# Cross attention in fp32: a new order of the opening (x of batch 0 alone, half of two weights, merges by two heads, filler products)

## Chip, cores and metric

One Trainium2 chip, one of its cores. The time is device microseconds of one execution of the kernel; lower is better.

## What is computed

Cross attention with a residual and a layer norm, all in float32. x has 8 batches of 100 rows of 128; the context has 8 batches of 1444 rows of 128; there are 16 heads of 64.

```python
qh = (x @ W_qs).reshape(B, 100, 16, 64)
kh = (ctx @ W_ks).reshape(B, 1444, 16, 64)
vh = (ctx @ W_vs).reshape(B, 1444, 16, 64)
attn = softmax(einsum('bqhd,bkhd->bhqk', qh, kh) / 8)
out = einsum('bhqk,bkhd->bqhd', attn, vh).reshape(B, 100, 1024) @ fc_w + fc_b
y = out + x
return (y - mean(y)) * rsqrt(var(y) + 1e-5) * ln_g + ln_b
```

## The kernel before, in words

**Merged weights.** The kernel never projects the context. For each head it merges the query and key weights to A (128 x 128, with the scale 1/8), and the value and output weights to M. The scores of a head are then (x A) ctx^T, and the output is the sum over heads of (attn ctx) M. TensorE makes the merges: `transpose_w` brings half a weight (four pairs of heads, names `("wqT", n)`, `("wkT", n)`, `("wvT", n)`) to the layout that `merge` reads, and an entry `("A", n)` or `("M", n)` is one bank with four heads (one of the halves of 64 rows each). ScalarE (the entries in `BY_ACT`) or VectorE copies the bank to SBUF.

**Tiles.** The 1600 rows of a batch (16 heads by 100 queries) are 13 tiles of 128. For each tile three chunks of scores are made, of 512, 512 and 420 keys (`scores`, L525 to L527: each operand is cut into a high part in a reduced format and the rest, and three products make one). VectorE takes the maximum of each chunk (L866) and of the tile (L870), ScalarE the exponential with its sum (L754, L759). TensorE transposes the weights (L649, L651), ScalarE and VectorE cut them into high and low (L836, L991), and for a group of three or four tiles `product` multiplies them with the context (L715 to L719). The groups of tiles lag by one: the product of the tiles 0 to 2 is made from tile 3 on. The sum of a group is divided (`attend`), projected with M (`project_out`) and normalised.

**Order of the work.** Each engine's order is written out by hand. TensorE runs ahead by one tile: in the step of tile t it makes, chunk by chunk, the scores of tile t+1 and the transposes of tile t. In batch 0 the list `early` stands ahead of the tiles: transposes of weights and of x, merges, the query projection `("q", 0)` of the first four heads, the context's transposes, and the scores of tile 0. `LATE` gives one more entry after each chunk of the tiles 0 to 2. From tile 3 on, `SIDES` gives entries at the end of a tile's step: the next context's transposes, and the queries of the batches 1 to 7 (`("Q", n)`, 16 products for the batches 1 to 3 and 16 for 4 to 7), made from transposes of x (`("X", 0)`, `("X", 1)`). A Q product's high and low half go to one of three slots of `stage` (two for the second set), and SyncE stores each half to memory, L399; ScalarE waits for the store before it fills a slot again (L771). The stage lies over the memory of `wT` and `fc_in`, from which M is merged. SyncE reloads a block of four heads of queries for the next batch when its last tile of the batch before has been scored (L412). Block 1 is first needed by the scores of tile 3, which TensorE makes in the step of tile 2. GpSimd cuts the context (L484, L489) and A (L498, L501).

**The opening loads.** SyncE issues half of the query weights (L372), all of x (L373), the other half (L374), fc_w and three rows (L375, L377), and later the value weights (L380). ScalarE issues half of the key weights (L748), the context (L364, L367) and the other half (L750). A warm-up of `WARM_UP` = 6 products of zeros runs on TensorE meanwhile (L614). In the listing, one fp32 product is two records of the profile.

Of the kernel before, what the change touches and what calls it, by code (L numbers as in the profile page):

```python
# [25 lines left out]
P = 128  # L26
HEADS = 16
WARM_UP = 6
# [36 lines left out]
def cross_attention(nc, x, ctx, w_q, w_k, w_v, fc_w, fc_b, ln_g, ln_b, out):  # L65
# [60 lines left out]
    def step_entries(kind, t):  # L126
# [17 lines left out]
    plain = [e for e in early + list(LATE.values()) if e[0] not in ("s", "q", "ctxT", "X")]  # L144

# [35 lines left out]
    with ExitStack() as stack:  # L181
# [71 lines left out]
        x_loaded, wv_loaded = sem("x_loaded"), sem("wv_loaded")  # L253
# [41 lines left out]
        def read_out(e, b):  # L295
# [67 lines left out]
        def load_ctx(sp, b):  # L363
            sp.dma_start(ctx_in[:, 0:FULL, :],  # L364
                         ctx[b, 0:P * FULL, :].rearrange("(p s) d -> p s d", s=FULL)).then_inc(ctx_loaded, 16)
            for copy in range(3):
                sp.dma_start(ctx_in[REST * copy:REST * copy + REST, FULL, :], ctx[b, P * FULL:K, :])\  # L367
                  .then_inc(ctx_loaded, 16)

        @block.sync  # L370
        def _(sp):
            sp.dma_start(w_in[:, 0:WHALF], w_q[:, 0:WHALF]).then_inc(wq_loaded[0], 16)  # L372
            sp.dma_start(x_in[:, :, :], x.rearrange("b q d -> q b d")).then_inc(x_loaded, 16)  # L373
            sp.dma_start(w_in[:, WHALF:], w_q[:, WHALF:]).then_inc(wq_loaded[1], 16)  # L374
            sp.dma_start(fc_in[:, :, :], fc_w.rearrange("(n p) d -> p n d", p=P)).then_inc(fc_loaded, 16)  # L375
# [40 lines left out]
            LOADS = {2: 0, 5: 1, 8: 2, 11: 3}  # L416
            FIRST_LOADS = {7: 0, 9: 1, 11: 2}
            CTX_STEP = 3

            def body(b, kind):  # L420
                for t in range(TILES):
                    if t == CTX_STEP and kind != LAST:
                        sp.wait_ge(ctx_lo_done, b * CHUNKS + CHUNKS)
                        sp.wait_ge(ctxT_ready, b * CHUNKS + CHUNKS)
                        load_ctx(sp, b + 1)
# [5 lines left out]
                    if (kind, t) == (1, 0):  # L431
                        load_queries(b, QBLOCKS - 1, 1)
                    if kind != LAST and t in (FIRST_LOADS if kind == 0 else LOADS):
                        load_queries(b + 1, (FIRST_LOADS if kind == 0 else LOADS)[t],
# [636 lines left out]
```

## Time and profile before

| | us |
|---|---|
| median of 3 runs (lowest, highest) | 648.97 (647.09, 649.53) |
| the profiled execution | 647.52 |
| its span, from first to last instruction | 645.8 |
| TensorE busy in the span | 629.0 (97%) |
| VectorE busy | 486.0 (75%) |
| ScalarE busy | 439.4 (68%) |
| GpSimd busy | 74.0 (11%) |

PE is TensorE's products, PEld its weight loads, which overlap them; DVE is VectorE, ACT ScalarE, POOL GpSimd, SP SyncE; a q behind the name is the engine's issuing side. PEclk is the clock that TensorE was granted, 1.00 for 2.4 GHz and 0.50 for 1.2 GHz. The execution's own time is 1.7 us over its span.

### The profile page before, as it was taken

How to read it: one execution, taken by the hardware profiler on the slowest of the kernel's cores; microseconds unless marked ns; L12 is line 12 of the kernel's file. 1: busy time of each engine (PE TensorE's matmuls, PEld its weight loads, DVE VectorE, ACT ScalarE, POOL GpSimd, SP SyncE). 2: the span in 40 equal slices, each digit the busy share in tenths (PEclk: the TensorE clock that was granted, in tenths of full speed). 3: DMA queues.
4: the chain of work that ended last, by engine and by line, in shares of the span. 5: the costliest groups of instructions: out<-in, count | busy, mean ns of one | idle time of the engine just before them, and what ended most of it. 6: DMA issues, size and time to landing. Idle time of an engine off the chain costs nothing.

```text
span 645.8 us, 11689 instructions
## 1 busy us (share of the span) xinstructions
PE 629.0 (97%) x3860; PEld 557.6 (86%) x3860; DVE 486.0 (75%) x1057; ACT 439.4 (68%) x1129; POOL 74.0 (11%) x93
## 2 busy tenths in 40 slices
PE   6989999999999999999999999999999999999997
PEld 5878987898889998899888988898888988889886
DVE  1776887768878688787887688776887787876884
ACT  2667776667777577766777577766777667766771
POOL 4230000500013000120003100130002100040000
PEclk7999999999999999999999999999999999999999
DMA  5104364352222423143121321211220322100111
GB/s 180 33 2 116 92 124 119 88 137 63 65 69 58 131 63 89 27 107 83 34 60 18 87 39 40 42 20 66 38 63 16 86 38 38 42 1 13 14 13 43
DMA packets 53044, 39.66 MB, mean 61 GB/s; under 512 B 36285, under 2 KB 50313, under 8 KB 53001
## 3 DMA queue, kind: packets, MB, share of 16 engines
q1 hardware_dynamic: 52424, 37.80, 25.2%
q10 hardware_dynamic: 576, 1.30, 0.6%
q8 instruction: 25, 0.41, 0.3%
q14 instruction: 19, 0.15, 0.1%
HBM read 27.15 MB, written 11.93 MB: 61 GB/s over the span
## 4 chain that ended last, share of the span: by engine, by line
PE 81%; DVE 10%; ACT 3%; issue 3%; DMA 2%; DVEq 0%; SPq 0%; ACTq 0%
PE tbank L649 16%; PE ring L525 9%; PE pv L715 9%; PE pv L717 8%; PE pv L716 8%; PE ring L526 8%; PE ring L527 8%; PE ring L726 4%; DVE wt_lo L991 3%; DVE mx L866 3%; ACT wt_hi L836 2%; PE ring L533 1%; PE tbank L651 1%; ACT weights L754 1%; DMA x_in<-in_x_dram 1%
## 5 line engine op out<-in xcount | busy, mean ns | idle before, releaser
L836 ACT ACTIVATE wt_hi<-tbank 128x512 fp32r<-128x512 f32 (+1 forms) x312 | 181.4, 583 | 171.2 <-PE tbank L649 114.7
L866 DVE TENSOR_REDUCE mx<-ring 128x1 f32<-128x512 f32 (+1 forms) x309 | 193.6, 652 | 87.9 <-PE ring L527 87.5
L991 DVE TENSOR_TENSOR wt_lo<-tbank,wt_hi 128x512 fp32r<-128x512 f32 (+3 forms) x312 | 189.4, 621 | 34.0 <-ACT wt_hi L836 33.7
L754 ACT ACTIVATE weights<-ring,neg_max 128x512 f32<-128x512 f32 (+1 forms) x309 | 200.4, 659 | 0.4
L649 PEld LDWEIGHTS tbank<-ident,weights 128*128 128x128 f32 (+1 forms) x1144 | 136.1, 140 | 54.9 <-issue 18.6
L649 PE MATMUL tbank<-ident,weights 128*128 128x128 f32 (+1 forms) x1144 | 176.8, 271 | 6.4 <-DVE wt_lo L991 5.7
L525 PE MATMUL ring<-ctxT_hi,q_hi 128*128 128x512 f32 (+2 forms) x309 | 137.9, 446 | 0.0
L715 PE MATMUL pv<-wt_hi,ctx_hi 128*128 128x384 f32 (+1 forms) x341 | 126.1, 370 | 0.0
L526 PE MATMUL ring<-ctxT_lo,q_hi 128*128 128x512 f32 (+2 forms) x309 | 118.0, 382 | 0.0
L527 PE MATMUL ring<-ctxT_hi,q_lo 128*128 128x512 f32 (+2 forms) x309 | 117.6, 381 | 0.0
L717 PE MATMUL pv<-wt_lo,ctx_hi 128*128 128x384 f32 (+1 forms) x341 | 116.9, 343 | 0.0
L716 PE MATMUL pv<-wt_hi,ctx_lo 128*128 128x384 f32 (+1 forms) x341 | 116.8, 343 | 0.0
L484 POOL TENSOR_TENSOR ctx_hi<-ctx_in,one 128x512 fp32r<-128x512 f32 (+1 forms) x24 | 23.3, 969 | 491.2 <-PE pv L717 462.2
L527 PEld LDWEIGHTS ring<-ctxT_hi,q_lo 128*128 128x128 f32 x309 | 58.0, 188 | 9.4
L715 PEld LDWEIGHTS pv<-wt_hi,ctx_hi 128*128 128x128 f32 x341 | 64.2, 188 | 1.5
L717 PEld LDWEIGHTS pv<-wt_lo,ctx_hi 128*128 128x128 f32 x341 | 63.9, 188 | 1.3
L716 PEld LDWEIGHTS pv<-wt_hi,ctx_lo 128*128 128x128 f32 x341 | 64.4, 189 | 0.8
L754 ACT ACTIVATION_READ_ACCUMULATOR weights<-ring,neg_max 128x1 f32 x309 | 62.2, 201 | 0.0
L525 PEld LDWEIGHTS ring<-ctxT_hi,q_hi 128*128 128x128 f32 x309 | 58.5, 189 | 2.1 <-ACT weights L754 0.3
L526 PEld LDWEIGHTS ring<-ctxT_lo,q_hi 128*128 128x128 f32 x309 | 59.0, 191 | 0.3
L759 ACT ACTIVATE weights<-ring,neg_max 128x72 f32<-128x72 f32 x103 | 33.7, 327 | 0.0
L995 DVE TENSOR_TENSOR wt_hi<-tbank,wt_hi 36x128 fp32r<-36x128 f32 (+1 forms) x104 | 30.1, 289 | 1.4
(121 smaller groups left out, 468.6 us busy)
## 6 DMA issues: line engine op xcount, KB each, us to landing
q_hi<-q_store_hi SPq DMA_DIRECT2D x28, 200.0 KB, 4.0
q_lo<-q_store_lo SPq DMA_DIRECT2D x28, 200.0 KB, 4.2
ctx_in<-in_ctx_dram SPq DMA_DIRECT2D x7, 704.0 KB
recip_rows<-recip_line SPq DMA_DIRECT2D x24, 192.0 KB, 4.4
q_store_hi<-stage SPq DMA_DIRECT2D x16, 200.0 KB, 2.7
q_store_lo<-stage SPq DMA_DIRECT2D x16, 200.0 KB, 3.9
q_store_hi<-stage SPq DMA_DIRECT2D x16, 150.0 KB, 2.8
q_store_lo<-stage SPq DMA_DIRECT2D x16, 150.0 KB, 3.0
```

What stands on the lines that cost most here:

```text
L525: pe.matmul(o, q_hi[:, lhs], ctxT_hi[:, parity, keys], start=True, stop=False)
L526: pe.matmul(o, q_hi[:, lhs], ctxT_lo[:, parity, keys], start=False, stop=False)
L527: pe.matmul(o, q_lo[:, lhs], ctxT_hi[:, parity, keys], start=False, stop=True).then_inc(scores_ready, 1)
L649: done = pe.transpose(dst[:, i, 0:r], weights[0:r, t % 2, keys_of(s)], ident[0:r, 0:r])
L715: pe.matmul(pv[:, 0:w], ctx_hi[:, s, :], hi, start=(s == 0), stop=False)
L716: pe.matmul(pv[:, 0:w], ctx_lo[:, s, :], hi, start=False, stop=False)
L717: done = pe.matmul(pv[:, 0:w], ctx_hi[:, s, :], lo, start=False, stop=False)
L754: done = act.activation(weights[:, t % 2, START[c]:START[c] + WIDTH[c]], src[:, 0:WIDTH[c]], ACT.Exp, bias=neg_max[:, t:t + 1], accum_out= ...
L759: done = act.activation(weights[:, t % 2, K:K + 2 * REST].rearrange("p (a k) -> p a k", a=2), again.broadcast_to([P, 2, REST]), ACT.Exp, b ...
L836: act.activation(wt_hi[g % 2][:, CS * c:CS * c + CS, at:at + r], tbank[k % TBANKS][:, :, 0:r], ACT.Copy).then_inc(wt_hi_done, 1)
L866: dve.tensor_reduce(mx[:, t, c:c + 1], src[:, 0:WIDTH[c]], AX.X, ALU.max).then_inc(chunk_max, 1)
L991: done = dve.tensor_tensor(wt_lo[g % 2][:, part, at:at + r], tbank[k % TBANKS][:, 0:n, 0:r], wt_hi[g % 2][:, part, at:at + r].bitcast(F32) ...
```

## The change

The opening is put in another order. SyncE loads x of batch 0 alone, then the three copies of the context's last 36 rows; the second halves of both weights, the other seven batches of x, and what follows wait until the context is in. ScalarE issues only the first key half and the context. `early` merges A0 to A3 with two heads each (the first eight heads, from the first halves alone), and the second weight halves are transposed behind the scores of tile 0. A4 and A5, four heads each, are made in the step of tile 0. The value weights move to the step of tile 1. Three of the four M entries move out of `LATE` into `SIDES` of the tiles 3 and 4, so the Q products begin at tile 5 instead of 3 and run on into tiles 0 to 2 of batch 1; the second set of Q products shifts too, and X1 from tile 0 to tile 3 of batch 1. SyncE's loads of the queries of batch 1 move to the tiles 9 and 12 of batch 0 and the tiles 0 and 4 of batch 1 (before: 7, 9, 11 and tile 0). There are two more products of zeros ahead and three behind the transpose of x.

```diff
-WARM_UP = 6
+WARM_UP, KEEP_WARM = 8, 3
...
-SIDES[1][0].append(("X", 1))
-Q_STEPS = [(0, t) for t in range(3, 13) for _ in range(2 - len(NEXT_CTX.get(t, [])))][:HEADS]
-Q_STEPS += [(1, t) for t in (1, 2, 3, 6, 8, 10)] + [(2, t) for t in (0, 1, 2, 3, 6, 8)] + [(3, t) for t in (0, 1, 2, 3)]
+for kind, t, e in ((0, 3, ("M", 1)), (0, 3, ("M", 2)), (0, 4, ("M", 3)), (1, 3, ("X", 1))):
+    SIDES[kind][t].append(e)
+Q_STEPS = [(0, t) for t in range(5, 13) for _ in range(2 - len(NEXT_CTX.get(t, [])))] + [(1, t) for t in range(3)]
+Q_STEPS += [(1, t) for t in (6, 8, 10)] + [(2, t) for t in (0, 1, 2, 3, 6, 8, 10)] + [(3, t) for t in (0, 1, 2, 3, 6, 8)]
...
-    early_bank = {("wqT", 0): T1_BANK, ("wkT", 0): 2, ("xT", 0): 3, ("A", 0): 0, ("A", 1): T0_BANK,
-                  ("ctxT", 0): 1, ("ctxT", 1): 4, ("q", 0): 2, ("ctxT", 2): T1_BANK, ("wqT", 1): 3, ("wkT", 1): 0,
-                  ("s", 0, 0): T0_BANK, ("s", 0, 1): 1, ("s", 0, 2): 4, ("A", 2): T1_BANK, ("A", 3): 2, ("q", 1): 3}
+    early_bank = {("wqT", 0): T1_BANK, ("wkT", 0): 2, ("xT", 0): 3, ("A", 0): 0, ("A", 1): T0_BANK, ("A", 2): 4,
+                  ("A", 3): PV_BANK, ("q", 0): 3, ("ctxT", 0): 1, ("ctxT", 1): 2, ("ctxT", 2): T1_BANK,
+                  ("s", 0, 0): T0_BANK, ("s", 0, 1): 1, ("s", 0, 2): 3, ("wqT", 1): 2, ("wkT", 1): T1_BANK}
...
-    LATE = {(0, 0): ("q", 2), (0, 1): ("wvT", 0), (0, 2): ("wvT", 1), (1, 0): ("q", 3), (1, 1): ("M", 0),
-            (1, 2): ("M", 1), (2, 0): ("M", 2), (2, 1): ("M", 3), (2, 2): ("X", 0)}
+    LATE = {(0, 0): ("q", 1), (0, 1): ("A", 4), (0, 2): ("A", 5), (1, 0): ("q", 2), (1, 1): ("wvT", 0),
+            (1, 2): ("wvT", 1), (2, 0): ("q", 3), (2, 1): ("M", 0), (2, 2): ("X", 0)}
...
-    BY_ACT = [("wkT", 0), ("A", 1), ("wkT", 1), ("A", 3), ("wvT", 0), ("M", 0), ("M", 3)]
+    BY_ACT = [("wkT", 0), ("A", 1), ("A", 3), ("A", 5), ("wvT", 0), ("M", 0), ("M", 2)]
...
+        def heads_of(e):
+            what, n = e
+            if what == "A" and n < 4:
+                return slice(4 * (n // 2) + n % 2, 4 * (n // 2) + n % 2 + 3, 2)
+            h = 8 + n % 2 if what == "A" else 8 * (n // 2) + n % 2
+            return slice(h, h + 7, 2)
...
             sp.dma_start(w_in[:, 0:WHALF], w_q[:, 0:WHALF]).then_inc(wq_loaded[0], 16)
-            sp.dma_start(x_in[:, :, :], x.rearrange("b q d -> q b d")).then_inc(x_loaded, 16)
+            sp.dma_start(x_in[:, 0, :], x[0]).then_inc(x_first_loaded, 16)
+            load_rest(sp, 0)
+            sp.wait_ge(ctx_loaded, 64)
             sp.dma_start(w_in[:, WHALF:], w_q[:, WHALF:]).then_inc(wq_loaded[1], 16)
+            sp.dma_start(wk_in[:, WHALF:], w_k[:, WHALF:]).then_inc(wk_loaded[1], 16)
+            sp.dma_start(x_in[:, 1:, :], x[1:].rearrange("b q d -> q b d")).then_inc(x_loaded, 16)
...
-            LOADS = {2: 0, 5: 1, 8: 2, 11: 3}
-            FIRST_LOADS = {7: 0, 9: 1, 11: 2}
+            LOADS = {2: [(1, 0)], 5: [(1, 1)], 8: [(1, 2)], 11: [(1, 3)]}
+            FIRST_LOADS = {9: [(1, 0)], 12: [(1, 1)]}
+            SECOND_LOADS = {0: [(0, 2)], 4: [(0, 3)]}
...
             for e in early:
                 start(e)
+                if e == ("xT", 0):
+                    fill(KEEP_WARM)
...
             act.dma_start(wk_in[:, 0:WHALF], w_k[:, 0:WHALF]).then_inc(wk_loaded[0], 16)
-            load_ctx(act, 0)
-            act.dma_start(wk_in[:, WHALF:], w_k[:, WHALF:]).then_inc(wk_loaded[1], 16)
+            load_full(act, 0)
```

TensorE's opening before, from the warm-up to the first scores. A row is a line of the kernel, the operation, output <- inputs (`ring`, `tbank` and `pv` are the PSUM banks), the shape and how often in a row.

```order
L614 MATMUL pv<-zeros 128x128 x6
L559 MATMUL tbank<-ident,w_in 128x128 x4
L559 MATMUL ring<-ident,wk_in 128x128 x4
L544 MATMUL ring<-ident,x_in 128x100
L568 MATMUL ring<-wkT,wT 128x128 x4
L568 MATMUL tbank<-wkT,wT 128x128 x4
L533 MATMUL ring<-ident,ctx_in 128x128 x8
L538 MATMUL ring<-xT,A 128x100 x4
L533 MATMUL tbank<-ident,ctx_in 128x128 x3
```

The same place in the changed kernel, whose lines are numbered anew (L598 is the zeros, L585 `transpose_w`, L592 `merge`).

```order
L598 MATMUL pv<-zeros 128x128 x8
L585 MATMUL tbank<-ident,w_in 128x128 x4
L585 MATMUL ring<-ident,wk_in 128x128 x4
L570 MATMUL ring<-ident,x_in 128x100
L598 MATMUL pv<-zeros 128x128 x3
L592 MATMUL ring<-wkT,wT 128x128 x2
L592 MATMUL tbank<-wkT,wT 128x128 x2
...
L592 MATMUL pv<-wkT,wT 128x128 x2
L564 MATMUL ring<-xT,A 128x100 x4
L559 MATMUL ring<-ident,ctx_in 128x128 x8
L559 MATMUL tbank<-ident,ctx_in 128x128 x3
```

The eight merges are split into four entries, and the query projection now stands ahead of all the context's transposes.

TensorE at the end of the step of tile 3 of batch 0, before: the last context product, the first two Q products, the next scores.

```order
L717 MATMUL pv<-wt_lo,ctx_hi 128x384
L552 MATMUL ring<-xT_hi,A_hi 128x300
L553 MATMUL ring<-xT_hi,A_lo 128x300
L554 MATMUL ring<-xT_lo,A_hi 128x300
L552 MATMUL ring<-xT_hi,A_hi 128x300
L553 MATMUL ring<-xT_hi,A_lo 128x300
L554 MATMUL ring<-xT_lo,A_hi 128x300
L525 MATMUL ring<-ctxT_hi,q_hi 128x512
```

The same place now.

```order
L750 MATMUL pv<-wt_lo,ctx_hi 128x384
L592 MATMUL ring<-fc_in,wT 128x128 x8
L551 MATMUL ring<-ctxT_hi,q_hi 128x512
L552 MATMUL ring<-ctxT_lo,q_hi 128x512
L553 MATMUL ring<-ctxT_hi,q_lo 128x512
```

M1 and M2, four heads each, stand where the Q products stood.

SyncE in tile 12 of batch 0 and tile 0 of batch 1, before: the reciprocals' row out and back, the store of Q15, and the load of the last query block of batch 1.

```order
L386 DMA recip_line<-recip 128x4
L391 DMA recip_rows<-recip_line 128x512
L399 DMA q_store_hi<-stage 128x3x100
L399 DMA q_store_lo<-stage 128x3x100
L412 DMA q_hi<-q_store_hi 128x400
L412 DMA q_lo<-q_store_lo 128x400
```

And now: the stores of Q11 and Q12, block 1, the store of Q13, block 2.

```order
L409 DMA recip_line<-recip 128x4
L414 DMA recip_rows<-recip_line 128x512
L422 DMA q_store_hi<-stage 128x3x100
L422 DMA q_store_lo<-stage 128x3x100
L422 DMA q_store_hi<-stage 128x3x100
L422 DMA q_store_lo<-stage 128x3x100
L435 DMA q_hi<-q_store_hi 128x400
L435 DMA q_lo<-q_store_lo 128x400
L422 DMA q_store_hi<-stage 128x3x100
L422 DMA q_store_lo<-stage 128x3x100
L435 DMA q_hi<-q_store_hi 128x400
L435 DMA q_lo<-q_store_lo 128x400
```

Each block's load stands two to three tiles later than before.

## Rows read from the trace of the kernel before

**Rows 1.** The page's first part: busy us, share, instructions.

```profile
PE 629.0 (97%) x3860; PEld 557.6 (86%) x3860; DVE 486.0 (75%) x1057; ACT 439.4 (68%) x1129; POOL 74.0 (11%) x93
```

**Rows 2.** Stretches: us, busy of PE, PEld, DVE, ACT, POOL, PEclk, DMA share, GB/s.

```profile
4.00:7.40 3.40, 1.13 (x9) 0.86 (x8) 0.69 (x1) 1.68 (x2) 0.00 (x0) 1.00 1.05 333
7.40:10.80 3.40, 1.22 (x5) 1.04 (x6) 0.26 (x1) 0.00 (x0) 1.44 (x2) 0.51 0.90 276
10.80:14.20 3.40, 3.40 (x20) 3.18 (x20) 0.69 (x1) 0.69 (x2) 3.32 (x4) 0.50 0.19 57
14.20:17.60 3.40, 3.40 (x17) 3.00 (x16) 1.82 (x3) 1.69 (x4) 2.75 (x5) 0.50 0.00 0
...
42.00:48.00 6.00, 4.16 (x26) 3.21 (x25) 4.56 (x12) 4.20 (x13) 0.00 (x0) 1.00 0.02 2
```

**Rows 3.** Timeline of the opening: start us, us, engine, line, operation, [idle before <-releaser].

```profile
1.13 2.93 PE L614 MATMUL pv<-zeros 128*128 128x128 f32 x12 [1.13 <-DVE zeros L952]
4.43 0.63 PE L559 MATMUL tbank<-ident,w_in 128*128 128x128 f32 x4 [0.37 <-DMA w_in<-in_L_xattn_W_qs_dram]
5.54 0.60 ACT L801 ACTIVATE wkT<-ring 128x512 f32<-128x512 f32 x1 [0.46 <-PE ring L559]
9.28 1.04 POOL L484 TENSOR_TENSOR ctx_hi<-ctx_in,one 128x512 fp32r<-128x512 f32 x1 [6.99 <-DMA ctx_in<-in_ctx_dram]
14.97 0.60 ACT L783 ACTIVATE ctxT_hi<-ring 128x512 fp32r<-128x512 f32 x1 [0.26 <-PE ring L533]
15.60 0.69 DVE L894 TENSOR_TENSOR ctxT_lo<-ring,ctxT_hi 128x512 fp32r<-128x512 f32 x1 [0.16 <-ACT ctxT_hi L783]
16.62 0.50 ACT L765 ACTIVATE q_hi<-ring 128x400 fp32r<-128x400 f32 x1 [1.06 <-PE ring L538]
17.16 0.57 DVE L888 TENSOR_TENSOR q_lo<-ring,q_hi 128x400 fp32r<-128x400 f32 x1 [0.87 <-ACT q_hi L765]
21.46 0.69 ACT L754 ACTIVATE weights<-tbank,neg_max 128x512 f32<-128x512 f32 x1 [2.21 <-DVE neg_max L870]
```

**Rows 4.** The chain that ended last, in order of time: start us, us, what.

```profile
1.28 8.25 DMA x_in<-in_x_dram
...
20.58 0.75 PE tbank L568 x5
...
22.22 1.06 PE ring L538 x8
23.29 0.26 PE ring L525
...
24.01 0.44 PE tbank L649 x4
...
32.10 1.08 PE ring L568 x8
```

**Rows 5.** Timeline, PE, around the first score product for tile 2.

```profile
28.26 0.48 PE L525 MATMUL ring<-ctxT_hi,q_hi 128*128 128x512 f32 x1
...
29.42 0.66 PE L649 MATMUL tbank<-ident,weights 128*128 128x128 f32 x4 [0.22 <-ACT weights L754]
```

**Rows 6.** Timeline, tiles 3 to 5 of batch 0: the waits of PE and ACT.

```profile
46.71 0.52 PE L649 MATMUL tbank<-ident,weights 128*128 128x128 f32 x3 [1.46 <-DVE wt_lo L991]
...
58.65 0.42 ACT L775 ACTIVATE stage<-ring 128x300 fp32r<-128x300 f32 x1 [1.46 <-DMA q_store_lo<-stage]
...
60.43 0.52 PE L649 MATMUL tbank<-ident,weights 128*128 128x128 f32 x3 [0.90 <-DVE wt_lo L991]
```

**Rows 7.** Timeline, SyncE's issues and PE at the start of batch 1.

```profile
108.85 0.43 SPq L386 DMA_DIRECT2D recip_line<-recip  x1
...
111.91 0.43 SPq L399 DMA_DIRECT2D q_store_hi<-stage  x1
...
119.56 0.40 PE L525 MATMUL ring<-ctxT_hi,q_hi 128*128 128x512 f32 x1
```

**Rows 8.** The page's DMA issues: count, KB each, median us to landing.

```profile
q_lo<-q_store_lo SPq DMA_DIRECT2D x28, 200.0 KB, 4.2
```

More of the change, by code:

```diff
@@ L303, in read_out @@
                 return xT_lo_done, n + 1
+            if what == "M":
+                return copied(("M", n))
             if what == "ctxT":
@@ L430, in body @@
                             store_queries(n)
[L431 to L434, printed above, removed]
-                                     1 if kind == 0 else LOOP if kind in (3, LOOP) else kind + 1)
+                    loads = FIRST_LOADS.get(t, []) if kind == 0 else LOADS.get(t, []) if kind != LAST else []
+                    if kind == 1:
+                        loads = SECOND_LOADS.get(t, []) + loads
+                    for ahead, n in loads:
+                        load_queries(b + ahead, n, LOOP if kind in (3, LOOP) else kind + ahead)
             batches(sp, body)
@@ L493, in body @@
                     pool.wait_ge(start_filled, filled(("wvT", 1)))
-                    for n in range(4):
+                    for n in range(6):
                         pool.wait_ge(*copied(("A", n)))
@@ L560, in transpose_w, with merge @@
                 return last
-            def merge(dst, right, n):
-                for i in range(4):
-                    h = 8 * (n // 2) + 2 * i + n % 2
+            def merge(dst, right, e):
+                for i, h in enumerate(range(HEADS)[heads_of(e)]):
                     half = slice(KD * (h % 2), KD * (h % 2) + KD)
@@ L570, in merge, with fill @@
                 return last
+            def fill(n):
+                for _ in range(n):
+                    pe.matmul(pv[:, 0:P], zeros[:, :], zeros[:, :], start=True, stop=True)
             def start(e):
@@ L587, in start @@
                 elif kind == "A":
-                    pe.wait_ge(*copied(("wqT", n // 2)))
-                    pe.wait_ge(*copied(("wkT", n // 2)))
-                    done = merge(dst, wkT, n)
+                    pe.wait_ge(*copied(("wqT", n // 4)))
+                    pe.wait_ge(*copied(("wkT", n // 4)))
+                    done = merge(dst, wkT, e)
                 elif kind == "M":
@@ L593, in start @@
                     pe.wait_ge(*copied(("wvT", n // 2)))
-                    done = merge(dst, fc_in, n)
+                    done = merge(dst, fc_in, e)
                 elif kind == "ctxT":
@@ L612, in _ @@
             pe.wait_ge(zeros_set, 1)
-            for _ in range(WARM_UP):
-                pe.matmul(pv[:, 0:P], zeros[:, :], zeros[:, :], start=True, stop=True)
+            fill(WARM_UP)
             pe.wait_ge(ident_ready, 1)
@@ L657, in side @@
                     wait_for_bank((what, t, n), b, kind)
-                    if what == "Q":
+                    if what == "M":
+                        pe.wait_ge(*copied(("wvT", n // 2)))
+                        merge(dst, fc_in, (what, n)).then_inc(start_filled, 1)
+                    elif what == "Q":
                         project_set(dst, n)
@@ L816, in side @@
                     src = bank((what, t, n), kind)
-                    if what == "Q":
+                    if (what, n) in BY_ACT:
+                        copy_start((what, n), src)
+                    elif what == "Q":
                         set_high(src, n)
@@ L959, in step_before @@
                     src = bank((what, t, n), kind)
-                    if what == "Q":
+                    if what == "M":
+                        if (what, n) not in BY_ACT:
+                            copy_start((what, n), src)
+                    elif what == "Q":
                         set_low(src, n)
```

62 lines of the change are left out of this document (35 added, 27 removed).

## The prediction

> **What bounds it now.** First the page [rows 1]: TensorE is busy 97% of the span, 629.0 us of 645.8, so whatever shifts its work earlier at the start shifts the end with it, and what any other engine saves is worth nothing by itself. Then the granted clock by stretches [rows 2]. From 4.0 to 7.4 us TensorE works 1.13 of 3.40 us, from 7.4 to 10.8 it works 1.22 us and the clock is 0.51, and it stays at 0.50 until 17.6, although TensorE is then busy for all 3.40 us of each stretch. 0.50 is the 1.2 GHz level, 1.00 the 2.4 GHz level. So the opening loses twice: an idle gap, and some 8 us of work at half speed. Then the opening [rows 3, 4]: in the chain the load of x runs from 1.28 for 8.25 us, and only at 9.5 TensorE can transpose x and go on to the merges, although the weights these need were copied at 6.14 (5.54 + 0.60). The context, for which GpSimd waited, was in by 9.28. Later idle times of TensorE are few [rows 6]: 1.46 us before 46.71 and 0.90 us before 60.43.
>
> **The change, part by part.** I follow TensorE's own order up to s(2,0), the first score product for tile 2, which starts at 28.26 now [rows 5], and compare the work done by then. The opening of TensorE's order is shown with the change.
>
> *Warm-up, 6 to 8 products.* Twelve records take 2.93 us [rows 3], about 0.21 us from one to the next, so four more cost 0.45 to 0.85 us and end at 4.5 to 4.9. The first transposes, which start at 4.43 now, start at about 4.6. The two groups take 0.44 us each (a group of four transposes, [rows 4]) and with the tail of the last end near 5.7, and ScalarE's copy of the keys' weights ends near 6.3 instead of 6.14.
>
> *x of batch 0 alone.* It is an eighth of a load that ended at 9.5, queued right behind the query weights, which were in at 4.43. Bounds are 4.4 and 9.5; an eighth of the way between them gives 5.1, before the 5.7 at which it is needed. I take no wait. *Three filler products* are six records of 0.13 us (eight take 1.06 to 1.08, [rows 4]), 0.8 us, and lie wholly under that copy: they cost nothing unless the copy gets faster.
>
> *Merges by two heads.* A0 to A3 are now two products each, for the same 8 heads. The other 8 heads took 1.64 us at the full clock (20.58 to 22.22, [rows 4]). They run from 6.4 to 8.1. The copies of the first halves overlap the later merges, so q(0) follows at once: 1.06 us [rows 4], to 9.2. The twelve context transposes at 0.44 us for four [rows 4] end at 10.4. The context must be in by 9.2; even its arrival of 9.28, with nothing taken off the queues ahead of it, would cost 0.1 us.
>
> *First scores.* Now the copies set the pace. ScalarE: q_hi 0.50, then ctxT_hi 0.60 [rows 3], so 9.3, 9.8, 10.4. VectorE: q_lo 0.57 to 10.4, three ctxT_lo of 0.69 and less [rows 3], ending at 11.1, 11.75 and 12.35. The score products follow these, the last ending at about 13.1. The three maxima are passes of the same shapes as ctxT_lo, 0.6 us apart, from 12.35, so with the maximum over the three the tile's maximum is out near 14.3 and the first exponential starts at 14.5, against 21.46 now [rows 3]: 7.0 us earlier.
>
> *Second halves behind the scores.* TensorE next has the two groups of the second weight halves, 0.9 us, to 14.05, and s(1,0), 0.72, to 14.8. The transposes of the first weights wait for the exponential, 0.8 us long, until 15.3: 0.5 us idle. Then in order four transposes 0.44, q(1) 1.06, s(1,1) 0.72 (23.29 to 24.01), transposes 0.44, A4 1.08, s(1,2) 0.59 (420 of 512 columns), transposes 0.44, A5 1.08 (a merge of four heads, as at 32.10; all [rows 4]): 21.1. By then the kernel before has also done q(2) and the two groups of value weights, 1.06 + 0.88 = 1.9 us. So the shift is 28.26 - 21.1 - 1.9 = **5.2 us**. The loads of the second halves go out when the context is in, at the latest at 9.3, and the halves are needed at 13.1; the first halves were in at 4.43 [rows 3], under 4.4 us after the start of everything, so at worst these land at 13.7 and cost 0.6 us; but the context no longer has seven eighths of x beside it and will be in well before 9.3, so I take 0. TensorE's stall before 29.42, 0.44 us (from 28.26 + 0.72, [rows 5]), is now covered by A5 (1.08 in place of 0.44), but the same stall appears one tile later, where the value weights (0.44) stand in place of a merge: 0.
>
> *Three output merges and the set products.* (Orders of batch 0, tile 3, with the change.) M1 and M2 now follow the product of tile 3, M3 that of tile 4, and Q products start at tile 5. Work is moved, not added. The wait of 1.46 us before 46.71, behind VectorE's xT_lo, stays. The 0.90 us before 60.43 goes: it comes from ScalarE waiting 1.46 us for a store of the stage to end [rows 6], since four products used the three slots in two tiles, with the context load ahead of their stores on SyncE's queue. Now tile 5 has one product and tile 6 two, and the context load has long been issued. Gain 0 to 0.9; I take **0.9**, as the releaser is gone. A store stall at tiles (1,0) to (1,2), where Q13 to Q15 now stand, has one product a tile and three slots, so I cost it at nothing.
>
> *Queries of batch 1.* Block 1 is now loaded in tile 12 of batch 0, behind four stores (SyncE's order, with the change). Now the reciprocals' row goes out at 108.85 and the next store at 111.91 [rows 7]; with two stores of each half, 0.4 us and more an issue, the load is issued near 112 to 114 and lands 4.2 us later [rows 8], at 116 to 118. It is needed by s of tile 3 in tile 2 of batch 1, at 119.56 [rows 7] or one product later. Hidden with 2 to 3 us to spare.
>
> *A rule against this.* In rows, a lightly idle TensorE keeps its clock: from 42 to 48 us it is busy 4.16 of 6.00 us at 1.00 [rows 2]. The Trainium skill, TensorE: Matmul & The Clock Gate, section "A second HAM failure mode: psum-queue depth-cycling", says that short idles between groups of products can make the clock fall and rise again. By it the gaps that the new opening has between 10.4 and 15.3 would bring the 1.2 GHz level back and the sum would be that of rival 1; by the row it is the sum above.
>
> **Sum.** 5.2 + 0.9 = 6.1 us. The profiled execution took 647.5 us (span 645.8 and 1.7 around it), which gives 641.4. The runs shown have a median of 648.97, 1.5 above it, which would give 642.9. I say **642.2**, between them. A half per cent, 3.2 us, is about what a measurement of this kernel can tell from no change.
>
> **Rivals.**
> 1. *The clock does not hold.* For it: busy 64-row merges and transposes from 10.8 to 14.2 did not raise it [rows 2], and the new opening is made of the same work, with gaps. Against it: it did hold through 4.16 of 6.00 us. Price: from about 7.4 on, 0.7 us of merges, 1.0 of q(0), 0.4 of the first transposes, then the tail of scores and second halves, 2.0 + 0.9, all doubled, less the part under the copies: 3 to 4 us. Time 645 to 646. Chance 0.15.
> 2. *The queries of batch 1 come late.* SyncE's queue is one line, and a store waits for VectorE. If the row of reciprocals and the stores run 5 us later than reckoned, s of tile 3 waits 2 to 3 us: 645 to 646. Against it: the margin above. Chance 0.05.
> 3. *The stage stall merely moves*, and the copies ahead of the first scores run behind by another 0.5 to 1 us: gain 4.2 to 5.2, time 643 to 644. This lies in the range of my forecast.
> 4. *Slower: the half clock lasts.* The place is the stretch from 7.4 us on. Each us at half speed loses 0.5 us of work. Up to 20.0 us this eats the whole 6.1; from 26.4 on the kernel is over 0.5% slower; a stretch that ends at 30 gives about 654. For it: it took from 9.58 to 17.6, 8 us of nearly unbroken work, to get the full clock back. Against it: continuous full-width work from 13 us on would have to fail where it sufficed now. Chance 0.03.
>
> **Chances and range.** Forecast with rival 3 as its upper part, 640.0 to 645.0: 0.77. Rivals 1 and 2 straddle 645.7, the bound of a half per cent under 648.97, about in equal parts. Faster 0.77 + 0.10 = 0.87, same 0.10, slower 0.03. The range, 640.0 to 645.8, takes in half of rivals 1 and 2 and both bounds of the store stall; its low end is 1.4 under 641.4, for a hand sum of some forty steps.
>
> **What would show it.** Right: no DMA wait of over 0.5 us on TensorE after 5 us; granted clock 1.00 from 4 us on; first exponential at 14.5 (14 to 15.5); s(2,0) near 21; one wait of 1.4 us around 39, none of 0.9 at tile 5. Wrong: a stretch of 0.50 clock after 7 us (rivals 1 and 4), a transpose of the context or x that waits for a DMA, or a score product of batch 1 released by q_hi or q_lo.

## The result and the profile after

| | before | this kernel |
|---|---|---|
| median, us (executions) | 647.15 (10) | 643.82 (10) |
| lowest, highest | 646.46, 649.53 | 642.29, 647.62 |
| profiled execution | 647.52 | 643.25 |
| its span | 645.8 | 641.5 |

The ratio of the new time to the old is 0.9947, with a 95% interval of 0.9928 to 0.9967: faster by 0.53%, 3.3 us by the medians, 4.3 us by the two spans. The forecast was 642.2 in 640.0 to 645.8, so the time lies in the range, 1.6 us above the number. Of the 6.1 us that the sum gave, 4.3 came by the spans and 3.3 by the medians. That the number was only 1.6 us off is in part luck: 642.2 was reckoned from a kernel before of 648.3 us, and the median of its ten executions is 647.15.

The page's first part, to be set beside [rows 1]: TensorE works 2.6 us less in a span that is 4.3 us shorter, with ten records more.

```profile
PE 626.4 (98%) x3870; PEld 556.2 (87%) x3870; DVE 486.6 (76%) x1059; ACT 439.2 (68%) x1129; POOL 74.2 (12%) x93
```

The stretches of the opening, in the columns of [rows 2]:

```profile
4.00:7.40 3.40, 3.40 (x23) 3.24 (x23) 0.92 (x2) 0.60 (x1) 0.21 (x1) 1.00 0.52 207
7.40:10.80 3.40, 3.25 (x36) 2.92 (x34) 1.45 (x4) 1.90 (x5) 3.24 (x4) 1.00 0.54 184
10.80:14.20 3.40, 2.88 (x17) 2.48 (x17) 3.40 (x6) 0.80 (x2) 3.24 (x6) 1.00 0.90 247
14.20:17.60 3.40, 3.16 (x22) 2.54 (x21) 2.35 (x6) 2.99 (x9) 0.86 (x1) 1.00 0.62 187
```

Both losses of [rows 2] are gone: TensorE is busy 3.40 us where it was busy 1.13, and the clock reads 1.00, the 2.4 GHz level, where it read 0.51 and 0.50. But from 10.8 to 17.6 it is idle for 0.76 us, where it worked without a gap before.

The timeline of all engines in the opening, in the columns of [rows 3]:

```profile
1.13 3.79 PE L598 MATMUL pv<-zeros 128*128 128x128 f32 x16 [1.13 <-DVE zeros L990]
4.71 1.06 PE L585 MATMUL tbank<-ident,w_in 128*128 128x128 f32 x4
...
6.18 0.25 PE L570 MATMUL ring<-ident,x_in 100*128 100x100 f32 x1
...
6.38 0.60 ACT L836 ACTIVATE wkT<-ring 128x512 f32<-128x512 f32 x1 [3.38 <-PE ring L585]
...
7.12 0.34 PE L592 MATMUL ring<-wkT,wT 64*128 64x128 f32 x1
7.19 1.04 POOL L509 TENSOR_TENSOR ctx_hi<-ctx_in,one 128x512 fp32r<-128x512 f32 x1 [4.90 <-DMA ctx_in<-in_ctx_dram]
...
8.52 1.11 PE L564 MATMUL ring<-xT,A 128*128 128x100 f32 x8
...
11.53 0.47 PE L551 MATMUL tbank<-ctxT_hi,q_hi 128*128 128x512 f32 x1 [0.52 <-DVE ctxT_lo L930]
...
14.61 0.69 ACT L786 ACTIVATE weights<-tbank,neg_max 128x512 f32<-128x512 f32 x1 [3.01 <-DVE neg_max L906]
...
15.54 0.63 PE L679 MATMUL tbank<-ident,weights 128*128 128x128 f32 x4 [0.24 <-ACT weights L786]
...
21.52 0.50 PE L551 MATMUL ring<-ctxT_hi,q_hi 128*128 128x512 f32 x1
...
23.92 1.11 PE L564 MATMUL ring<-xT,A 128*128 128x100 f32 x8 [0.99 <-ACT A L836]
```

No product waits for a load after 5 us. The first exponential starts at 14.61 (21.46 in [rows 3]), s(2,0) at 21.52 (28.26 in [rows 5]). A new wait stands at 23.92: q(2) needs A5, whose copy ScalarE has behind the exponentials of tile 1. The chain of waits shows the queue: six records of the exponentials (three pieces, and the reads of their sums), 1.93 us together, one more, and only then the copy.

```profile
21.14 1.93 ACT weights L786 x6
23.07 0.21 ACT weights L791
23.29 0.49 ACT A L836
23.78 0.14 issue
23.92 1.11 PE ring L564 x8
```

Further on, the timeline of TensorE around the tiles 3 and 4, where [rows 6] showed the waits of 1.46 and 0.90 us. The first is still there with another name and 1.63 us; the second is gone.

```profile
37.65 0.51 PE L551 MATMUL ring<-ctxT_hi,q_hi 128*128 128x512 f32 x1 [1.63 <-DVE xT_lo L918]
...
42.65 1.71 PE L592 MATMUL ring<-fc_in,wT 64*128 64x128 f32 x16
...
49.58 1.16 PE L592 MATMUL ring<-fc_in,wT 64*128 64x128 f32 x8 [0.15 <-DVE M L987]
```

And a wait that the prediction didn't have, at the turn to batch 1: ScalarE's copy of a query product waits for the store that frees its slot, and TensorE stands 1.53 us behind it (SPq rows are SyncE's issues).

```profile
99.05 0.37 SPq L422 DMA_DIRECT2D q_store_hi<-stage  x1
99.46 0.49 SPq L422 DMA_DIRECT2D q_store_lo<-stage  x1
...
102.08 0.42 ACT L807 ACTIVATE stage<-ring 128x300 fp32r<-128x300 f32 x1 [1.17 <-DMA q_store_lo<-stage]
...
104.92 0.52 PE L679 MATMUL tbank<-ident,weights 128*128 128x128 f32 x3 [1.53 <-DVE wt_lo L1032]
```

**The shift along the kernel.** Comparing starts of the same score product tells where time is won or lost, once the work that one kernel has put off is taken out. At s(2,0) the shift is 6.74 us, of which 1.9 is put-off work: 4.8. At the first scores of tile 7 it is 6.82 (63.51 before, 56.69 now), with four Q products put off at 0.42 each (two take 0.83 us from 99.56 to 100.39): 5.1. At tile 2 of batch 1 it is 4.97, with two Q products and the 0.3 us of X1 put off: 3.8. At the end nothing is put off: 4.3 by the spans. So nearly all is won before tile 2, a little more up to tile 7, where the wait of 0.90 us is gone, and over 1 us is lost at the turn to batch 1. Where the last half a microsecond is won back is not shown.

### The profile page after: what moved, and what is told of

The parts are those of the page before. It is cut to its first block, busy times and chain, and to the rows that moved or that the text cites. A ratio compares the mean times of both kernels' runs of the same rounds, so it can differ in the third digit from the quotient of the medians.

```text
span 641.5 us, 11718 instructions
## 1 busy us (share of the span) xinstructions
PE 626.4 (98%) x3870; PEld 556.2 (87%) x3870; DVE 486.6 (76%) x1059; ACT 439.2 (68%) x1129; POOL 74.2 (12%) x93
## 4 chain that ended last, share of the span: by engine, by line
PE 85%; DVE 8%; ACT 3%; issue 2%; DMA 1%; DVEq 0%; ACTq 0%; SPq 0%
PE tbank L679 17%; PE ring L551 9%; PE pv L748 9%; PE pv L749 9%; PE pv L750 9%; PE ring L552 9%; PE ring L553 9%; PE ring L759 4%; DVE mx L902 3%; DVE wt_lo L1032 2%; PE tbank L681 2%; ACT weights L786 1%; ACT wt_hi L872 1%; PE ring L559 1%; PE ring L592 1%
```

## The experiments

Two theories at the start. Theory 1: the wait for x is all that the new opening removes, and the new order of merges and queries only has to keep out of its way. Theory 2: the order itself, with the fillers and loads, gives part of the gain. The median of the kernel before on these chips was 647.9 in each of three series.

**1. x of batch 0 alone, nothing else (x_first_only).** On the kernel before:

```diff
...
-            sp.dma_start(x_in[:, :, :], x.rearrange("b q d -> q b d")).then_inc(x_loaded, 16)
+            sp.dma_start(x_in[:, 0, :], x[0]).then_inc(x_first_loaded, 16)
             sp.dma_start(w_in[:, WHALF:], w_q[:, WHALF:]).then_inc(wq_loaded[1], 16)
+            sp.dma_start(x_in[:, 1:, :], x[1:].rearrange("b q d -> q b d")).then_inc(x_loaded, 16)
...
                 if kind == "xT":
-                    pe.wait_ge(x_loaded, 16)
+                    pe.wait_ge(x_first_loaded, 16)
...
                 elif kind == "X":
+                    pe.wait_ge(x_loaded, 16)
```

> The kernel before with one edit: x of batch 0 is loaded alone behind the first query half, the other seven batches behind the second. Theory (the gap behind the load of x, and the half clock that follows it, are the whole loss): the transpose of x starts at 5.5 to 6 us, the merges at 6.2, the clock stays at 1.00, TensorE then waits for the context until at most 9.3, and the first exponential starts near 15.5 to 16.5 instead of 21.5. The time falls by 4 to 6 us, as much as by the whole change. Rival (the early context, the two-head merges and the fillers carry it): the wait for the context takes the place of the wait for x, the clock falls to 0.50 behind it, and the time falls by under 2 us.

Measured: median 641.37 us (641.36 to 644.65, 4 executions), ratio 0.9924 (0.9893 to 0.9954). This one edit gives the whole gain of the change, and by the medians more; whether it is more is taken up in the experiments 9 and 10. Its stretches:

```profile
4.00:7.40 3.40, 2.11 (x16) 1.90 (x16) 0.86 (x2) 1.53 (x2) 0.00 (x0) 1.00 0.96 343
7.40:10.80 3.40, 3.28 (x32) 2.95 (x31) 1.55 (x3) 1.87 (x4) 1.98 (x2) 1.00 0.89 255
10.80:14.20 3.40, 3.40 (x20) 2.70 (x19) 3.31 (x6) 1.44 (x3) 3.32 (x4) 1.00 0.60 173
14.20:17.60 3.40, 3.40 (x29) 3.10 (x30) 1.48 (x4) 2.54 (x8) 2.26 (x5) 1.00 0.11 41
```

TensorE has no gap at all from 10.8 to 17.6 us, where this change has 0.76 us, because there the second weight halves stand between the context's transposes and the scores, and two four-head merges and q(1) stand behind these. Two rows of its timeline of TensorE: the merges, and s(2,0) after the same work as at 28.26 in [rows 5], 6.4 us earlier against the 4.8 of this change.

```profile
6.81 0.79 PE L570 MATMUL ring<-wkT,wT 64*128 64x128 f32 x5 [0.69 <-ACT wkT L804]
...
21.85 0.47 PE L527 MATMUL ring<-ctxT_hi,q_hi 128*128 128x512 f32 x1
```

**2. The change with x loaded whole (x_whole).**

```diff
-            sp.dma_start(x_in[:, 0, :], x[0]).then_inc(x_first_loaded, 16)
+            sp.dma_start(x_in[:, :, :], x.rearrange("b q d -> q b d")).then_inc(x_loaded, 16)
...
-            sp.dma_start(x_in[:, 1:, :], x[1:].rearrange("b q d -> q b d")).then_inc(x_loaded, 16)
...
```

> The changed kernel with x loaded whole in the place of x of batch 0. Theory: the transpose of x waits until about 7 to 8.5 us (less than the 9.5 of before, since the second halves are held back), TensorE idles 1.5 to 3 us, and 1.5 to 3 us of the gain are lost if the clock holds, 4 to 5 if it falls. Rival (x is not what matters): within 1 us of the changed kernel.

Measured: 647.97 us (647.45 to 648.88, 10 executions), ratio 1.0002 (0.999 to 1.0015). All the gain is gone, as the theory had it for a clock that falls. In the timeline of TensorE the transpose of x waits for the load as before; in the stretches the clock has fallen behind that gap:

```profile
8.76 0.31 PE L568 MATMUL ring<-ident,x_in 100*128 100x100 f32 x1 [2.14 <-DMA x_in<-in_x_dram]
```

```profile
7.40:10.80 3.40, 2.04 (x18) 1.92 (x20) 0.32 (x2) 0.00 (x0) 1.24 (x2) 0.87 0.24 60
10.80:14.20 3.40, 3.40 (x24) 3.18 (x23) 0.83 (x3) 1.34 (x4) 3.32 (x4) 0.62 0.92 280
```

Experiments 1 and 2 settle the main point for theory 1: the split of x is enough for the gain, and without it there is none.

**3. No fillers (no_filler).** `WARM_UP, KEEP_WARM = 8, 3` becomes `6, 0`.

> The changed kernel with 6 products of zeros ahead and none behind the transpose of x. Theory (the fillers lie under the copy of the keys' weights, and the first transposes start 0.3 us sooner without the two extra): clock 1.00 throughout, the first merge 0.2 to 0.4 us earlier, time 0 to 0.4 us less. Rival (the fillers are what keeps the clock up): a stretch at 0.50 after 7.4 us and 2 to 4 us more.

Measured: 643.37 us (643.0 to 643.72, 4 executions), ratio 0.9937 (0.992 to 0.9954). The clock stays at 1.00. The first merge starts at 7.33 (7.12 with them), not earlier as expected, but this execution also had slower first transposes (1.09 and 1.06 us, against 1.06 and 0.78). By the times the fillers cost nothing, and in these four executions they bought nothing that shows.

**4. No wait for the context on SyncE (no_hold).** The line `sp.wait_ge(ctx_loaded, 64)` ahead of the second halves is taken out.

> The changed kernel without SyncE's wait for the context ahead of the second halves, so that these and the rest of x go out at once. Theory (the context is needed only at 9.4, and was in at 7.2): the context comes in near 9.3 as before the change, TensorE waits for it 0 to 0.3 us, time within 0.5 us. Rival (the hold is needed): the context comes after 10 us and the time grows by over 1 us.

Measured: 643.6 us (642.72 to 645.69, 6 executions), ratio 0.994 (0.9911 to 0.997): no difference. The context is in by 7.14, as with the wait (7.19), not by 9.3. So holding the other loads back protects nothing here. The context was in by 9.49 with x loaded whole (x_whole) and by 8.74 with the split alone (x_first_only); which of the other moves in the queues brings it to 7.1 was not tried.

**5. One query product from tile 12 to tile 4 (stores).**

```diff
-Q_STEPS = [(0, t) for t in range(5, 13) for _ in range(2 - len(NEXT_CTX.get(t, [])))] + [(1, t) for t in range(3)]
+Q_STEPS = [(0, t) for t in (4, 5, 6, 6, 7, 8, 8, 9, 10, 10, 11, 11, 12)] + [(1, t) for t in range(3)]
```

> The changed kernel with one Q product moved from tile 12 of batch 0 to tile 4, behind M3, so that tile 12 has one, as before the change. In the changed kernel ScalarE waits 1.17 us at 102.08 for a store of the stage, and TensorE 1.53 us before 104.92. Theory (that wait is the store of Q9's slot, three slots for two products in each of the tiles 10, 11 and 12): both waits fall under 0.5 us and the time falls by 0.8 to 1.3 us. Rival (the stall moves to another tile, or is made up later because TensorE is ahead): the time changes by under 0.4 us.

Measured: 642.62 us (641.54 to 645.73, 8 executions), ratio 0.9909 (0.9895 to 0.9924), so 1.2 us under this change by the medians. Its interval lies wholly under that of this change, so the gain is clear of the noise. Its profiled execution was its slowest, 645.73, and the only one of the eight with a granted clock of 0.997; the others have 0.999 or 1.000. The wait at the turn to batch 1 is gone there too; another one, a tile earlier, was long (timeline), and the clock fell behind it (stretches):

```profile
97.91 0.42 ACT L807 ACTIVATE stage<-ring 128x300 fp32r<-128x300 f32 x1 [3.49 <-DMA q_store_lo<-stage]
99.21 0.56 PE L679 MATMUL tbank<-ident,weights 128*128 128x128 f32 x3 [2.02 <-DVE wt_lo L1032]
```

```profile
98.00:100.00 2.00, 0.79 (x5) 0.63 (x6) 1.36 (x3) 1.01 (x4) 0.00 (x0) 1.00 0.01 2
100.00:102.00 2.00, 2.00 (x10) 2.00 (x10) 1.92 (x8) 1.86 (x6) 0.00 (x0) 0.70 0.00 0
102.00:104.00 2.00, 2.00 (x8) 1.81 (x7) 0.63 (x3) 1.07 (x4) 0.00 (x0) 0.50 1.05 260
```

All traces together part the two waits. The one near 105 (109 in x_whole) is there in all seven traces with two products in tile 11 and two in tile 12: 1.53 in the change, 1.60 in its repetition, 1.52 to 1.82 in the other five. In the trace of the kernel before and in the six others that have one product in tile 12 it is at most 0.37 us. That wait belongs to the schedule. The one near 98 is nothing in the trace of the change, 0.76 in that of its repetition and 1.27 in q2_later, all with the same products in the same tiles, so its size belongs to the execution: to how late a store lands.

**6. The queries one place later (q2_later).** So that A5's copy has more time, in `LATE`:

```diff
-    LATE = {(0, 0): ("q", 1), (0, 1): ("A", 4), (0, 2): ("A", 5), (1, 0): ("q", 2), (1, 1): ("wvT", 0),
+    LATE = {(0, 0): ("q", 1), (0, 1): ("A", 4), (0, 2): ("A", 5), (1, 0): ("wvT", 0), (1, 1): ("q", 2),
```

> The changed kernel with the entries of tile 1's first two chunks exchanged: the value weights' first half first, then q(2), which needs A4 and A5. In the changed kernel TensorE waits 0.99 us at 23.92 for ScalarE's copy of A5, which stands behind the exponentials of tile 1. Theory: that wait goes, tile 2's first scores come 0.5 to 1 us earlier, and the time falls by 0.4 to 0.9 us. Rival (ScalarE and VectorE are as far behind and hold the next transposes instead): under 0.3 us.

Measured: 644.31 us (641.75 to 645.75, 6 executions), ratio 0.9938 (0.9918 to 0.9958): nothing gained that shows against the noise. The 0.99 us wait is gone and tile 3 comes 1.30 us earlier, but then the clock falls (stretches of this kernel):

```profile
34.00:36.00 2.00, 0.66 (x4) 0.42 (x4) 0.62 (x3) 2.00 (x7) 1.92 (x2) 1.00 0.04 8
36.00:38.00 2.00, 1.70 (x5) 1.30 (x6) 1.70 (x6) 0.23 (x1) 0.29 (x1) 0.59 0.05 5
38.00:40.00 2.00, 2.00 (x10) 1.84 (x9) 0.79 (x2) 0.60 (x1) 0.00 (x0) 0.56 0.00 0
40.00:42.00 2.00, 2.00 (x14) 2.00 (x13) 1.95 (x5) 1.66 (x4) 0.00 (x0) 1.00 0.62 40
```

Behind the two waits of tile 3, 0.38 and 1.63 us, the next four microseconds run at or near the 1.2 GHz level. That took 1.55 us. By the rule that the prediction weighed (the Trainium skill, TensorE: Matmul & The Clock Gate, section "A second HAM failure mode: psum-queue depth-cycling"), short idles between groups of products make the clock fall and rise. This trace agrees with it, and that of the change shows that such idles need not do it: there the same two waits stand as far apart, before 35.35 and 37.65, TensorE works 1.99 of 4.00 us (2.36 from 34 to 38 us in q2_later), and the clock stays:

```profile
34.00:36.00 2.00, 1.62 (x10) 0.92 (x8) 1.71 (x5) 1.97 (x6) 2.00 (x2) 1.00 0.00 0
36.00:38.00 2.00, 0.37 (x3) 0.31 (x3) 0.85 (x4) 1.57 (x5) 1.51 (x2) 1.00 0.00 0
```

So the two waits alone do not decide it, and what does stays open. The mean granted clock of the executions fits a dip in five of the six (0.995 to 0.997); the sixth, with 0.999, took 641.75 us, the lowest. So the edit may well be worth its 0.99 us where the clock holds; one execution does not show it.

**7. Both edits (both).**

> The changed kernel with the two edits together (one Q product from tile 12 to tile 4, value weights ahead of q(2)). Theory: the two gains add up to 1.2 to 2.2 us under the changed kernel, and the time is 4.8 to 5.8 us under the kernel before. Rival: no more than one of the two shows.

Measured: 643.11 us (642.64 to 643.61, 6 executions), ratio 0.9925 (0.9911 to 0.994). TensorE has no wait over 0.33 us behind a store, and the clock dips at tile 3 in the same way (0.71 and 0.50 from 36 to 40 us; all six executions have a mean granted clock of 0.997); the span ends 0.2 us under that of the change. The gains of both edits, about 2.5 us by their waits, went mostly into the dip.

**8. Two merges on the same half of the rows (same_half).** M1 and M2 follow each other at tile 3 and read different halves of the 64 rows, and their 16 records take 1.63 us up to the next product (42.65 to 44.28), where one merge apart takes 1.09. Here M1 is followed by M3, which reads the same half; ScalarE copies M3 in place of M2, so that the two banks still go to different engines:

```diff
-for kind, t, e in ((0, 3, ("M", 1)), (0, 3, ("M", 2)), (0, 4, ("M", 3)), (1, 3, ("X", 1))):
+for kind, t, e in ((0, 3, ("M", 1)), (0, 3, ("M", 3)), (0, 4, ("M", 2)), (1, 3, ("X", 1))):
...
-    BY_ACT = [("wkT", 0), ("A", 1), ("A", 3), ("A", 5), ("wvT", 0), ("M", 0), ("M", 2)]
+    BY_ACT = [("wkT", 0), ("A", 1), ("A", 3), ("A", 5), ("wvT", 0), ("M", 0), ("M", 3)]
```

> The changed kernel with M1 and M3 (both odd heads, rows 64 to 127) at tile 3 and M2 at tile 4. M1 and M2, of different halves, took 1.64 us together there, while a single M took 1.08. Theory (products from the two halves of the rows overlap, and adjacency is what lets them): M1 and M3 take 2.1 to 2.2 us, M2 1.1, and the time grows by 0.3 to 0.6 us. Rival (16 records in one row are faster whatever their rows): 1.6 us, no difference.

Measured: 643.86 us (643.16 to 644.83, 4 executions), ratio 0.9936 (0.9917 to 0.9956), no difference that the times can show; in the timeline of TensorE the pair takes 0.34 us more (2.05 against 1.71 us):

```profile
42.68 2.05 PE L592 MATMUL ring<-fc_in,wT 64*128 64x128 f32 x16
```

**9 and 10. The change and the split alone, again, side by side on one chip (after_again, x_first_again).** Experiment 1 went past both theories' numbers in only four executions, and one of them took 644.65 us; so it is set against the change directly.

> The changed kernel itself, unedited, on the same chip as the next three. Expected at 643 to 644.5 us, 3.3 to 4.3 under the kernel before, with a wait of 1 us for A5's copy near 24 in its trace, and a store stall of 0 to 2 us near 100.

> The kernel before with x of batch 0 loaded alone, unedited from the first try, in more rounds. Theory (the split of x is the whole gain, and the rest of the change costs 1 to 2 us of it in TensorE idle time): 641.5 to 642.5 us, 1.2 to 2.5 under the changed kernel on the same chip. Rival (the first try's four runs were lucky): within 0.7 us of the changed kernel.

Measured: 644.3 us (643.76 to 644.73, 5 executions), ratio 0.9944 (0.9931 to 0.9958), for the change; 641.16 us (640.84 to 644.68, 6 executions), ratio 0.9917 (0.9894 to 0.9939), for the split alone. By the medians the split alone is 3.1 us faster than the whole change, more than was expected; by the two ratios it is 1.7 us, as expected. The two differ, and the intervals of the ratios still overlap a little, because two of its six executions took 644.4 and 644.7 us; experiment 11 shows what such executions can be.

**11. The old order with all the new loads (loads_all).** Still open was whether the loads or the order of merges and queries costs the rest. On the kernel of experiment 1:

```diff
...
+            load_rest(sp, 0)
+            sp.wait_ge(ctx_loaded, 64)
             sp.dma_start(w_in[:, WHALF:], w_q[:, WHALF:]).then_inc(wq_loaded[1], 16)
+            sp.dma_start(wk_in[:, WHALF:], w_k[:, WHALF:]).then_inc(wk_loaded[1], 16)
             sp.dma_start(x_in[:, 1:, :], x[1:].rearrange("b q d -> q b d")).then_inc(x_loaded, 16)
...
-            load_ctx(act, 0)
-            act.dma_start(wk_in[:, WHALF:], w_k[:, WHALF:]).then_inc(wk_loaded[1], 16)
+            load_full(act, 0)
```

> The kernel before in its order of work, with all of the change's opening loads (x of batch 0, the context's last rows on SyncE, the second halves and the rest of x held until the context is in). Theory (the loads are not what costs the change its 1 to 2 us; the new order of merges and queries is): within 0.5 us of the kernel with x of batch 0 alone, with the context in near 7.2 instead of 8.7. Rival (the held second halves or the later value weights cost): more than 0.8 us over it, and a wait for a weight in the trace.

Measured: 641.8 us (641.04 to 644.69, 6 executions), ratio 0.9913 (0.9895 to 0.9931). The new loads cost nothing that shows (0.6 us by the medians, nothing by the ratios). The fillers cost nothing either (experiment 3), so what is left is the new order of the merges, queries and side entries: it costs about 2 us, 1.7 by the ratios and 3.1 by the medians of the experiments 9 and 10. The profiled execution took 644.02 us and tells more. Its timeline of TensorE, beside that of x_first_again (640.92 us) below it:

```profile
4.69 1.09 PE L567 MATMUL tbank<-ident,w_in 128*128 128x128 f32 x4 [0.62 <-DMA w_in<-in_L_xattn_W_qs_dram]
...
7.41 1.41 PE L576 MATMUL ring<-wkT,wT 64*128 64x128 f32 x5 [0.61 <-ACT wkT L809]
...
14.44 0.47 PE L533 MATMUL tbank<-ctxT_hi,q_hi 128*128 128x512 f32 x1
```

```profile
4.69 0.66 PE L561 MATMUL tbank<-ident,w_in 128*128 128x128 f32 x4 [0.63 <-DMA w_in<-in_L_xattn_W_qs_dram]
...
6.56 0.79 PE L570 MATMUL ring<-wkT,wT 64*128 64x128 f32 x5 [0.69 <-ACT wkT L804]
...
11.82 0.47 PE L527 MATMUL tbank<-ctxT_hi,q_hi 128*128 128x512 f32 x1
```

The work is the same, in the same order, from the same start at 4.69, but in the first execution each product takes up to twice as long until about 12 us, and s(0,0) starts 2.62 us later. That is most of the 3.1 us between the two times. So an opening can run at the full pace or at the half pace, with one and the same kernel order. Of the five traces with the split and only six products of zeros ahead, two have the half pace until about 12 us (this one and that of experiment 12); of the seven with the split, eight products ahead and three fillers, none has it after 7 us. Whether the fillers guard against it is not shown: the split alone with the fillers was not run.

**12. The split alone, with X0 moved (x_first_x0).** The 1.46 us wait of [rows 6] hangs on the transposed x and its copies; here X0 is made one place earlier: `(2, 1): ("M", 3), (2, 2): ("X", 0)` becomes `(2, 1): ("X", 0), (2, 2): ("M", 3)`.

> The kernel with x of batch 0 alone, and X0 (the transposes of x for the batches 1 to 3) exchanged with M3, so that ScalarE and VectorE cut x in the middle of tile 2 and not at its end. Theory (VectorE idles 1.4 us for xT_hi, which stands behind ScalarE's exponentials, and TensorE then 1.46 us behind it): VectorE's wait for xT_hi goes, TensorE's 1.46 us near 40 falls under 0.5, and the time falls by 0.8 to 1.5 us more. Rival (TensorE is simply ahead there and M3's copy holds it as long): under 0.3 us.

Measured: 642.55 us (639.53 to 643.2, 6 executions), ratio 0.9906 (0.9886 to 0.9927), the lowest ratio of all, though its interval covers those of its neighbours. In its timeline of TensorE the wait has fallen from 1.46 to 0.50 us, and one of 0.38 us before it is gone:

```profile
41.55 0.52 PE L652 MATMUL tbank<-ident,weights 128*128 128x128 f32 x3 [0.50 <-DVE wt_lo L994]
```

Its profiled execution had the half-pace opening, as that of experiment 11 did, so those two traces compare: at s(2,0) it is 0.32 us behind, at the first scores of tile 5 it is 1.21 us ahead (45.50 against 46.71). In these two traces the edit gives 1.5 us. The times agree, if the two groups that they fall into are taken for the two openings: 639.5 and 640.3 against 640.8 to 642.0 in the experiments 10 and 11, and 642.5 to 643.2 against 644.0 to 644.7. By that reading its median is above that of experiment 10 because four of its six executions were of the slower group; only the profiled ones show their opening, so it is a reading and not a proof.

## Why the prediction came out as it did

**The wait for x and the clock: right.** x was there when wanted, the transpose at 6.18 waited for nothing, no stretch after 7 us is at 0.50, and x_whole shows that without the split of x the rest of the change gives none.

**First exponential and s(2,0): right within 0.4 us, by errors that cancel in part.** First transposes 4.71 (4.6 said), but they ran at half pace, 0.85 us up to the next group and not 0.44, so that the merges began at 7.12 and not at 6.4. Merges then took 1.4 us in place of 1.7. First exponential 14.61 (14.5 said), s(2,0) 21.52 (21.1 said): 4.8 us where the step said 5.2. The 0.5 us idle ahead of the first weight transposes was 0.24, and 0.52 ahead of s(0,0) stood beside it.

**The stall that "appears one tile later", costed at nothing: the step that failed first.** The prediction moved the stall along with its cover (0.44 us as it reckoned, 0.22 in [rows 5]). It came in both places: q(2) waited 0.99 us for A5, and the transposes of the next tile 0.21 us at 28.98. The prediction reckoned when the bank of A5 is filled and not when ScalarE gets to copy it: the entry had moved to where its copy stands behind the exponentials of tile 1, 2.1 us of queue.

**Three output merges: the 0.90 us wait at tile 5 is gone, as said.** The tile-3 wait stayed, as said, at 1.63 us. The two adjoining merges took 1.63 us in place of two times 1.09, which was not foreseen.

**The store wait "at tiles (1,0) to (1,2) costs nothing": wrong.** The prediction counted one product a tile in batch 1 and left out what the tiles just before had put in the slots. The new table has two products in tile 11 and two in tile 12, where the kernel before had two and one; with three slots the second product of tile 12, copied at 102.08, waits for a store that was issued near 99. It cost 1.53 us of TensorE against 0.16 and 0.36 before. `stores` and `both`, with one product in tile 12, do not have it.

**The queries of batch 1: hidden, with about the margin said.** The load was issued at 106.78 and 107.23. In the profile the two halves land 4.9 and 5.0 us later (4.2 said), by 112.2, and the scores of tile 3 at 114.36 waited for nothing: 2.1 us to spare, where 2 to 3 were said. (The prediction's 112 to 114 are on the time axis of the kernel before, 5.2 us later at this place.)

**The rivals.** Rival 1 (the clock does not hold) did not decide this trace: 2.88 and 3.16 of 3.40 us busy kept the level of 1.00 in the opening. By the rule of the Trainium skill that the prediction cites (TensorE: Matmul & The Clock Gate, section "A second HAM failure mode: psum-queue depth-cycling") it could have fallen there. At other places it did fall: in q2_later, both and stores behind 0.66, 0.66 and 0.79 of 2.00 us busy. But the change kept it through 0.37 of 2.00 us (36 to 38 us). Rivals 2 and 4 were not seen. Rival 3 was the nearest: a gain of 4.2 to 5.2 us and 643 to 644 us, of which its first half held (a store wait that moves) and its second did not (the copies ahead of the first scores were on time).

**What the sum left out altogether** is that the old order was worth something. Against the split alone, this change starts its merges 0.3 us later and is idle 0.8 us before tile 2; 0.5 us more are spread over small steps. That is the 1.6 us between 4.8 and 6.4 at s(2,0). Then come 1.0 us more of waits in the tiles 1 and 2 (0.99 and 0.21 against 0.22) and 0.3 in the tiles 3 and 4 (1.63 against 1.46, and 0.15 at 49.58), less the tile-5 wait, which the split alone still has (0.72 us), and 0.5 more of store waits at the turn to batch 1 (1.53 against 0.66 and 0.34), less the 0.55 by which the adjoining merges are shorter: 1.6 + 1.0 + 0.3 - 0.7 + 0.5 - 0.6 = 2.1, against 1.9 by the spans. Against the kernel before, where the tile-5 wait was 0.90 us and the store waits 0.16 and 0.36, the same terms give 4.8 - 1.0 - 0.3 + 0.9 - 1.0 + 0.6 = 4.0, against 4.3 by the spans. How the 0.5 us of the opening divides stays open, and so does why the store near 98 lands late in some executions.

## What to carry to other kernels

Ask of each load at the start what its first consumer needs of it, and load that alone; here one eighth of a tensor was worth 5 to 6 us, and the reordering built around it took about 2 of them back. Test the smallest part of a change by itself before the whole is kept. When an entry is moved between tiles, follow its bank copy into the other engine's queue, and recount the slots where the tail of a shifted table ends up.

## What the runs showed of the hardware

**The pace at the start differs between executions.** Four transposes at 4.69 take 0.66 us in one execution and 1.09 us in another of the same early order. The first is near full pace from there on, the second only from about 12 us, and the end moves by about 3 us. The granted-clock column reads 1.00 for both over these stretches, so there the durations of like records are the better witness. The Trainium skill, TensorE: Matmul & The Clock Gate, section "What's actually happening", says that the number of slow products at a kernel's start varies from run to run; these traces agree. It also puts the penalty of a slow start at under 1% of a typical kernel's span. The 3.1 of 641 us here, 0.5%, agree, and are yet as large as the effect under study.

**Two merges on different halves of the rows overlap.** 16 records took 1.71 us, and 2.05 on the same half, in one trace each; the executions' times do not part the two. The Trainium skill, TensorE: Matmul & The Clock Gate, section "Part 3: Packing small matmuls — row/col tiling", says that a weight load overlaps running products when the row groups differ; the two rows agree with it.

**The time that a store takes to land varies.** With the same products in the same tiles, ScalarE waited 1.64 us for the slot of the second product of tile 11 in the trace of the change and 2.72 in that of q2_later (3.49 in stores, which has the same products in the tiles 5 to 11). TensorE waited nothing, 1.27 and 2.02 us behind it, up to 0.3% of the whole time from one wait.
